# A three-layer interaction network in one kernel: split weights made by sides, another order of the first two chunks' work, and chunk 2 by parts of the fields

## What was changed

It has four parts. `w1_hi` and `w1_lo` are made in two halves, one for each side of prev, each as soon as its weights are there. In chunk 0 splits 7 and 9 go in parts, before it was 8 and 9. Layer 2 of chunk 0 has its first 6 tiles before `turn(0)` and the other 14 behind it, before it was 12 and 8. Chunk 2's layer 1 takes the order of chunks 0 and 1: both sides of part 0 of the fields, then both sides of part 1; before, it took one side after the other. Besides, on-chip buffers of 128 bytes or more in a partition are aligned to 128 bytes.

```diff
-WHOLE = {0: tuple(range(SPLITS - 2)), 1: (0, 1, 3), CHUNKS - 1: (5, 8)}
+WHOLE = {0: (0, 1, 2, 3, 4, 5, 6, 8), 1: (0, 1, 3), CHUNKS - 1: (5, 8)}
 
-BY_PARTS = 2
+BY_PARTS = 3
+ALIGN = 128
...
         def sb(name, shape, dt=fp32):
-            return ctx.enter_context(nc.sbuf_tensor(name, shape, dt))
+            align = ALIGN if 4 * math.prod(shape[1:]) >= ALIGN else 32
+            return ctx.enter_context(nc.sbuf_tensor(name, shape, dt, align_bytes=align))
...
-            pool.wait_ge(w1_hi_made, 1)
-            nc.gpsimd.tensor_tensor(w1_lo[:, :], w1_raw[:, :], w1_hi[:, :].bitcast(fp32),
-                                    ALU.subtract).then_inc(w1_lo_made, 1)
+            for r in range(2):
+                pool.wait_ge(w1_hi_made, r + 1)
+                of = slice(r * TX * O, (r + 1) * TX * O)
+                nc.gpsimd.tensor_tensor(w1_lo[:, of], w1_raw[:, of], w1_hi[:, of].bitcast(fp32),
+                                        ALU.subtract).then_inc(w1_lo_made, 1)
...
-            for h in range(2):
-                for r in range(2):
+            for r in range(2):
+                for h in range(2):
                     act.wait_ge(w1_here[h][r], 16 * weight_loads(h, r))
-            nc.scalar.copy(w1_hi[:, :], w1_raw[:, :]).then_inc(w1_hi_made, 1)
+                of = slice(r * TX * O, (r + 1) * TX * O)
+                nc.scalar.copy(w1_hi[:, of], w1_raw[:, of]).then_inc(w1_hi_made, 1)
             own_to_psum(1)
-            high_part(8)
+            high_part(7)
             high_part(9)
...
                 if parted(n) == 1:
-                    pe.wait_ge(w1_lo_made, 1)
+                    pe.wait_ge(w1_lo_made, 2)
...
-            for g in range(2):
-                sums2(0, g)
+            sums2(0, 0)
             turn(0)
-            for g in range(2, PIECES):
+            for g in range(1, PIECES):
                 sums2(0, g)
```

More of the change, by code:

```diff
@@ L3 @@
 from contextlib import ExitStack
+import math
 B, M, D = 512, 40, 16
```

## The computation

```python
for w, b in ((w0, b0), (w1, b1), (w2, b2)):
    h = prev.shape[1]
    o = w.shape[0]                       # 128
    wr = w.reshape(o, h, m)
    out = jnp.einsum('bhd,bmd,ohm->bod', prev, x, wr) + b[None, :, None]
    out = jax.nn.relu(out)
    half = o // 2
    prev = out[:, :half]
    direct.append(out[:, half:])
feat = jnp.concatenate(direct, axis=1).sum(-1)
return feat @ wl.T
```

## Where the time went without the edit

| | before |
|---|---|
| median of 3 runs | 490.3 us (488.49 to 493.56) |
| profiled execution | 489.11 us, span 487.3 us |
| TensorE (PE) busy | 478.1 us, 98% |
| VectorE (DVE) busy | 443.5 us, 91% |
| GpSimd (POOL) busy | 354.9 us, 73% |
| ScalarE (ACT) busy | 318.1 us, 65% |
| chain that ended last | 78% TensorE, 8% DMA, 4% VectorE |
| granted TensorE clock | 1.00 |

### Its profile

One profiled execution on the slowest core, in us unless ns is written; L12 is line 12 of the kernel. 1 busy time (PEld: TensorE's weight loads), 2 busy tenths in 40 slices (PEclk: granted clock), 3 DMA queues, 4 the chain that ended last, 5 costly groups with the idle time before them and its releaser, 6 DMA issues.

```text
span 487.3 us, 6761 instructions
## 1 busy us (share of the span) xinstructions
PE 478.1 (98%) x2472; PEld 312.5 (64%) x2472; DVE 443.5 (91%) x333; ACT 318.1 (65%) x406; POOL 354.9 (73%) x155
## 2 busy tenths in 40 slices
PE   8999996999999999999999999999999999999998
PEld 3444564666776766677676667766666776667765
DVE  3687998999999999999999999999999999997777
ACT  1347386685966768596675959667595866759331
POOL 1070597988879698887969878796987879698710
DMA  7999963556535363653546465354555536041000
GB/s 213 260 248 237 235 213 111 162 188 189 189 115 203 103 214 124 189 189 111 190 117 192 147 189 186 102 200 123 160 178 184 181 99 192 1 140 77 0 1 0
DMA packets 23552, 74.95 MB, mean 154 GB/s; under 512 B 4191, under 2 KB 5456, under 8 KB 21472
## 3 DMA queue, kind: packets, MB, share of 16 engines
q1 hardware_dynamic: 22688, 74.13, 51.1%
q10 hardware_dynamic: 832, 0.40, 0.4%
HBM read 74.51 MB, written 0.00 MB: 153 GB/s over the span
## 4 chain that ended last, share of the span: by engine, by line
PE 78%; DMA 8%; DVE 4%; SPq 3%; issue 3%; ACT 2%; POOL 1%; DVEq 0%; ACTq 0%; POOLq 0%
PE acc L727 25%; PE acc L664 15%; PE acc L700 13%; PE acc L705 12%; PE acc L701 12%; DMA fields<-xf 5%; DVE z L334 4%; DMA w_raw<-w 2%; SPq L213 1%; POOL z_lo L481 1%; ACT prev L523 1%; SPq L256 1%; PE acc L691 1%; SPq L260 0%; ACT w_hi L633 0%
## 5 line engine op out<-in xcount | busy, mean ns | idle before, releaser
L481 POOL TENSOR_TENSOR z_lo<-z,z_hi 128x1024 fp32r<-128x1024 f32 x147 | 348.0, 2391 | 84.8 <-ACT z_hi L505 84.5
L334 DVE TENSOR_TENSOR z<-prev,fields 128x1024 f32<-128x1024 f32 (+2 forms) x224 | 365.5, 1672 | 31.4 <-ACT prev L517 16.5
L505 ACT CAST z_hi<-z 128x1024 fp32r<-128x1024 f32 x147 | 154.0, 1049 | 77.2 <-PE acc L705 38.3
L727 PE MATMUL acc<-z,w_sb 128*64 128x256 f32 x1280 | 141.7, 381 | 0.0
L700 PE MATMUL acc<-z_hi,w_hi 128*128 128x512 f32 x294 | 123.9, 421 | 3.1 <-ACT prev L523 3.1
L727 PEld LDWEIGHTS acc<-z,w_sb 128*64 128x64 f32 x1280 | 90.6, 137 | 49.9 <-issue 6.1
L701 PE MATMUL acc<-z_hi,w_lo 128*128 128x512 f32 x294 | 114.8, 390 | 0.0
L664 PE MATMUL acc<-z,w_sb 120*128 120x512 f32 x224 | 99.1, 592 | 0.0
L705 PE MATMUL acc<-z_lo,w_hi 128*128 128x512 f32 x294 | 91.2, 392 | 2.4 <-POOL z_lo L481 2.4
L523 ACT ACTIVATE prev<-acc,bias_sb 32x512 f32<-32x512 f32 x128 | 82.5, 644 | 2.5
L664 PEld LDWEIGHTS acc<-z,w_sb 120*128 120x128 f32 x224 | 42.5, 190 | 47.7 <-issue 46.0
(11 more groups left out here) (36 smaller groups left out, 62.1 us busy)
## 6 DMA issues: line engine op xcount, KB each, us to landing
shifted<-xs SPq DMA_DIRECT2D x45, 384.0 KB
fields<-xf SPq DMA_DIRECT2D x32, 512.0 KB, 5.4
fields<-xf SPq DMA_DIRECT2D x16, 1024.0 KB, 5.2
fields<-xf SPq DMA_DIRECT2D x32, 256.0 KB, 6.3
shifted<-xs SPq DMA_DIRECT2D x45, 96.0 KB
own<-xs SPq DMA_DIRECT2D x16, 192.0 KB
shifted<-xs SPq DMA_DIRECT2D x15, 192.0 KB
own<-xs SPq DMA_DIRECT2D x16, 48.0 KB
```

The lines of the kernel that those rows point to most:

```text
L334: return nc.vector.tensor_tensor(z.rearrange("p (t n) -> p t n", n=CHUNK), prev[:, None, :].to_broadcast([128, b - a, CHUNK]), slot[:, at ...
L481: nc.gpsimd.tensor_tensor(z1_lo[:, slot, :], z1[:, slot, :], z1_hi[:, slot, :].bitcast(fp32), ALU.subtract).then_inc(z1_lo_made, 1)
L505: nc.scalar.copy(z1_hi[:, n % RING1, :], z1[:, n % RING1, :]).then_inc(z1_hi_made, 1)
L727: last = nc.tensor.matmul(acc[H * h:H * (h + 1), :], w2_sb[:, j * H:(j + 1) * H], z2[:, at:at + HALF], start=g == 0 and t == a, stop=g == ...
```

## A guess before measuring

TensorE was taken to bound the kernel. Overlapping start-up gains, about 2.7 us by the common limit plus perhaps 0.5 us of later low-part waits, gave 490.3 - 3.2 = 487.1 us, 8 times in 10 between 483.8 and 490.3.

## Measured

Run time stayed within half a per cent, up by 0.46%.

The changed kernel takes 491.49 us (median of 22 runs, 490.15 to 494.78), the kernel before beside it 489.26 us (22 runs, 486.94 to 493.56). The ratio is 1.0046, with a 95% interval of 1.0028 to 1.0063: 2.2 us slower. The forecast was 487.1 us and 3.2 us faster.

What follows compares the result with a forecast made beforehand.

Steps and rivals of the forecast that it cites:

- The aligned buffers I take as neutral.: On-chip buffers of the whole kernel: aligning them to 128 bytes was taken to change the time by nothing.
- TensorE sets the end, and idle time is won at the start: TensorE, busy throughout 150 to 430 us: only its idle time near the start can be won, reaching the end whole; 3.2 us.
- The first term: Layer 1 of chunk 0: making split weights by sides readies w_lo sooner and cuts low-part waits; 1.5 us expected.
- The second term: Before chunk 2's layer 1: longer filler for TensorE's 2.74 us idle, ScalarE's emptying of chunk 1's layer 1 about 2.7 us sooner.
- The strongest opposite case: Start-up: removed filler bares a wait for chunk 1's first parted split, low parts keep pace, placement adds waits elsewhere; 492 us.

Runs made afterwards that it cites:

- the first four experiments: Changed kernel without alignment (487.35 us); kernel before with alignment alone (493.91), with 128 unused bytes before z1_hi (493.46), with them before the first tensor (489.90).

## Looking back

### Why the prediction was wrong

**The main cause: 128 bytes of placement.** The changed kernel is 2.2 us slower because its alignment of buffers moved layer 1's moving operands (z1_hi, z1_lo) by 128 bytes against its weights (w1_hi, w1_lo), and the fp32r products then took 4 to 6 ns longer on average (421, 390 and 392 ns before, 427, 394 and 396 after). A chunk has 60 of them and took 28.95 instead of 28.64 us. From the start of layer 2 in the chunk at 128 us to the start of the last block of layer 2 (128.17 to 466.62 us before, 127.60 to 469.64 after) that is 3.6 us. The kernel has 147 splits in parts; at 0.031 us each (0.31 us for the ten of a chunk) that is an estimate of 4.6 us in all. With the alignment alone taken back the changed kernel ran in 487.35 us (ratio 0.9951 to the kernel before) at 28.64 us a chunk; with the alignment alone put into the kernel before, that took 493.91 us (1.0069) at 28.95. So the alignment cost 4.1 us between medians (491.49 against 487.35; by the ratios 4.6), and the rest of the change won about 2.4.

**The step that failed: "The aligned buffers I take as neutral."** The prediction put this term at nothing and gave no reason. It measured 4 us and more, larger than the whole forecast gain of 3.2. Nothing in the profile before could price it, but the addresses could have shown that something moved: all large buffers behind `pick` shifted by 128 bytes, and the weights in front of it did not. It is a small term a piece, and there are 882 pieces (three groups of 294) on an engine that hardly ever waits.

| kernel | distance from w1_hi to z1_hi | us a chunk | ratio to before |
|---|---|---|---|
| before | 487 x 256 bytes | 28.64 | 1 |
| before, all buffers 128 bytes up | 487 x 256 | 28.64 | 0.9995 |
| changed, alignment undone | 487 x 256 | 28.64 | 0.9951 |
| changed, 128 bytes more before z1_hi | 488 x 256 | 28.64 | 0.9943 |
| before, 64 bytes before z1_hi | 487.25 x 256 | 28.76 | one run |
| before, 128 bytes before z1_hi | 487.5 x 256 | 28.95 | 1.0087 |
| before, aligned | 487.5 x 256 | 28.95 | 1.0069 |
| changed | 487.5 x 256 | 28.95 | 1.0046 |

Shown is that the pace follows this distance, and neither the address nor the order of the work. The weights of all layers moved as one block, and so did z1_hi, z1_lo and z2, so no single pair of buffers was tested; but only the fp32r products became longer. That TensorE's two reads, of the next weights and of the moving operand, meet in the memory is the natural reading, and only argued: no run took one of the two reads away. The Trainium skill says otherwise in TensorE: Matmul & The Clock Gate, section "Step-by-step: what each phase is for": "Loading the next tile's weights doesn't steal SBUF read bandwidth from the running matmul." What is measured is that for fp32r products of 512 columns the places of the two operands are not indifferent to each other here: 28.64 against 28.95 us a chunk.

**What was right in kind: TensorE sets the end, and idle time is won at the start.** The forecast summed 3.2 us from the start-up. With the alignment undone, or its effect cancelled by 128 unused bytes in front of z1_hi, the kernel was 2.4 us (487.35 us, ratio 0.9951) and 2.8 us (487.32 us, ratio 0.9943) faster than the kernel before. In the profiled executions, counted from the start of layer 1 of chunk 0 to the start of layer 2 in the chunk at 128 us, the kernel before took 108.21 us and these two 105.48 and 105.44: 2.7 and 2.8 us.

**The first term held, but its size hangs on a transfer.** Making the split weights by sides was to win 1.5 us in layer 1 of chunk 0. From the start of that layer to the start of layer 0 of chunk 1 the kernel before took 18.08 us and the changed one 16.59, so 1.49 us were won; the two other profiled executions with the new order took 16.59 and 16.58. The old order, profiled five times, took anything from 16.60 to 19.44 us. It follows when ScalarE could cast the weights, after their transfer had landed: at 24.71 us in the kernel before, at 26.34 in the slowest of the five (that with the alignment alone), and at 23.28 in the fastest, that with 64 unused bytes in front of z1_hi:

```profile
23.28 2.34 ACT L634 CAST w_hi<-w_raw 128x2560 fp32r<-128x2560 f32 x1 [0.83 <-DMA w_raw<-w]
...
37.09 6.17 PE L665 MATMUL acc<-z,w_sb 120*128 120x512 f32 x14
```

There the old order lost nothing. So this part of the change wins between nothing and some 2.8 us, by how late the weights land, and the 1.5 us were right for the one execution they were read from.

**The second term was about right where a transfer landed in time, and far off where it did not.** The longer filler (56 instructions, 6.26 us, instead of 32, 3.67 us) did cover the 2.74 us of idle time before layer 1 of chunk 2. The forecast had ScalarE empty layer 1 of chunk 1 about 2.7 us sooner. But it let ScalarE's chain start as much earlier as TensorE did. ScalarE first copies `own` of chunk 2, and in the changed kernel that transfer landed at 43.91 us, after ScalarE had waited 2.70 us for it. So layer 1 of chunk 1 found no z1 ready, TensorE idled 1.98 us where the filler had been, and its next start after the emptying came only 0.60 us earlier (76.73 against 77.33), 0.41 us counted from the start of layer 1 of chunk 0. In the profiled execution without the alignment the same transfer landed at 42.31 us, the idle time was 0.53 us, and layer 1 of chunk 2 started at 75.67 us, which by the same count is 2.3 us sooner. A wait of 1.1 us for a low part soon after the filler's old place stands in all the profiled executions with the new order; it is the order's own. The DMA engines were at a busy share of 1.04 from 40 to 50 us. That the spread of the landings comes from them was not tested.

**The strongest opposite case named half of it.** It gave 492 us for a bared wait where the filler was removed and "a microsecond or two" from the new placement, as "a wait elsewhere". The bared wait came (1.98 us), but was outweighed by the idle time that went. The placement of the buffers, if that is what it meant, cost about twice the upper figure, and as longer products on TensorE, not as a wait. That the 491.49 us lie so near its 492 is luck.

### What to carry to other kernels

Adding or aligning a buffer moves all buffers behind it, and where TensorE streams fp32r tiles without a pause, that alone was worth 0.31 us in a chunk of 28.64 (1.1%) here. Compare the addresses of stationary and moving operands before and after a change; in this kernel both distances that were a multiple of 256 bytes (487 and 488 times) were fast, and a gap tensor of 128 bytes turned 491.49 us (ratio 1.0046) into 487.32 (0.9943). Profile a start-up more than once: when transfers landed moved single stages by up to 2.8 us between executions here. When a change wins at the start and loses steadily, the interval between two equal groups of a stage, taken over many chunks, separates the two to a hundredth of a microsecond, where the total time mixes them.

### What the runs showed of the hardware that was not expected

An fp32r product of 512 columns took 0.23 us from start to start in the traces. With the distance between its weights and its moving operand 128 bytes off a multiple of 256, a split of six took 1.40 instead of 1.36 us. An offset of 64 bytes cost 0.12 us a chunk, 128 bytes 0.31 us. The float32 products of layers 0 and 2, whose operands moved against each other by the same 128 bytes, did not change (6.01 us for 14 and 8.78 us for 80 instructions in either kernel).

The granted clock fell to the lower of its two levels (1.2 GHz) for about 3 us in three of the eight profiled executions, each time right after the 2.7 us idle stretch before layer 1 of chunk 2. In the kernel before with the alignment alone, by windows (last columns: granted clock, DMA share, GB/s), after idle time that ended at 78.96 us:

```profile
78.00:80.00 2.00, 1.04 (x4) 0.90 (x5) 2.00 (x1) 1.95 (x4) 0.00 (x0) 0.96 0.37 145
80.00:82.00 2.00, 2.00 (x6) 1.55 (x5) 2.00 (x3) 1.68 (x2) 1.99 (x1) 0.50 0.00 0
82.00:84.00 2.00, 2.00 (x7) 1.57 (x7) 2.00 (x2) 0.62 (x2) 2.00 (x2) 0.69 0.21 20
```

In 80 to 82 us TensorE got through 6 instructions at 0.50, where the kernel before did 10 at 1.00. Two other executions with the same idle stretch, that of the kernel before among them, kept the full clock, and so did all three executions in which the longer filler had closed it.

The runs beside the profiled ones, each with its mean granted clock on record, say how often. Of 38 runs of the kernel before, 31 were below 1.00 (0.993 to 0.997), and of the 36 runs with the longer filler none was. Yet the fall cost no time that these runs show: in the 31 runs beside the first four experiments, the kernel before took 489.7 us in the median with it (25 runs) and 489.8 without (6 runs). The traces offer a reason. At full clock TensorE waits for GpSimd's low parts right behind that place, 0.60 and 0.66 us in the kernel before; in the execution above it has no such wait. From the start of layer 1 of chunk 2 to the next layer 2 that execution took 21.89 us (78.96 to 100.85), and the changed kernel, at the same pace and with its clock full, 21.85 (76.73 to 98.58).
